# ScalarE takes the whole gathered row out of PSUM, and messages, sums and additions run one unit later

## The diff under test

ScalarE copies all 81 columns of the gathered row to SBUF (`taken`), and the message reads them there instead of in PSUM; a PSUM buffer is released by that copy instead of by the message. ScalarE's gate for two units back now stands before the copy of the present unit; before, the gate for one unit back stood at the end of the unit. VectorE forms the message three units back (before: two), TensorE sums four units back (before: three), and VectorE adds five units back (before: four). The end of the stage is rewritten to match.

```diff
-    fj, prod = [take(U0, G) for _ in range(Q0)], [take(U0, G) for _ in range(2)]
+    taken, prod = [take(U0, TW) for _ in range(Q0)], [take(U0, G) for _ in range(2)]
+    hj, fj = [a[:, :, 0:H + 1] for a in taken], [a[:, :, H + 1:TW] for a in taken]
...
# ScalarE
                         q = h * Q0 + k
+                        if not before(q, 2):
+                            gate(q - 2, o if k >= 2 else (o + 3) % 4, (k + 3) % Q0)
                         act.wait_ge(hm_ready, q + 1)
                         if not before(q, Q0):
-                            act.wait_ge(prod_ready, q - (Q0 - 1))
-                        nc.scalar.copy(fj[k], hm[(o + k) % 2][:, :, H + 1:TW]).then_inc(fj_ready, 1)
+                            act.wait_ge(msg_ready, q - (Q0 - 1))
+                        nc.scalar.copy(taken[k], hm[(o + k) % 2]).then_inc(hm_taken, 1)
...
-                    if main and not before(q, 1):
-                        gate(q - 1, o if k else (o + 3) % 4, (k + 4) % Q0)
...
# TensorE
                         if not before(q, 2):
-                            pe.wait_ge(msg_ready, q - 1)
+                            pe.wait_ge(hm_taken, q - 1)
...
-                        if not before(q, 3):
-                            spread(q - 3, o if k >= 3 else (o + 3) % 4, (k + 2) % Q0)
+                        if not before(q, 4):
+                            spread(q - 4, o if k >= 4 else (o + 3) % 4, (k + 1) % Q0)
...
# VectorE
-                nc.vector.tensor_tensor(msg[k], hm[(o + k) % 2][:, :, 0:H + 1], t[k], ALU.mult).then_inc(msg_ready, 1)
+                nc.vector.tensor_tensor(msg[k], hj[k], t[k], ALU.mult).then_inc(msg_ready, 1)
...
-                dve.wait_ge(fj_ready, q + 1)
+                dve.wait_ge(hm_taken, q + 1)
                 nc.vector.tensor_tensor(prod[i], ei, fj[k], ALU.mult).then_inc(prod_ready, 1)
...
                     build(h, o, k, w, b)
-                    if not before(q, 2):
-                        message(q - 2, o if k >= 2 else o1, (k + 3) % Q0)
+                    if not before(q, 3):
+                        message(q - 3, (k + 2) % Q0)
...
-                    if not before(q, 4):
-                        add(q - 4, o if k >= 4 else o1, (k + 1) % Q0, b if k >= 4 else b1)
+                    if not before(q, 5):
+                        add(q - 5, o1, k, b1)
```

More of the change, by code:

```diff
@@ L1826, in layer0 @@
         sem("const"), sem("short"), sem("fields"), sem("row_mm"), sem("row_copied"), sem("rows_out"), sem("fields_out"), sem("table"))
-    od_ready, os_ready, oh_ready, hm_ready, fj_ready, ei_ready = (
-        sem("od"), sem("os"), sem("oh"), sem("hm"), sem("fj"), sem("ei"))
+    od_ready, os_ready, oh_ready, hm_ready, hm_taken, ei_ready = (
+        sem("od"), sem("os"), sem("oh"), sem("hm"), sem("hm_taken"), sem("ei"))
     prod_ready, adapt_ready, adaptc_ready, t_ready, msg_ready = (
@@ L1989, in _ @@
             over_ticks(act, END, step)
+            gate(LAST - 2, (NH - 1) % 4, 3)
             gate(LAST - 1, (NH - 1) % 4, 4)
@@ L2076, in _ @@
             over_ticks(pe, END, step)
-            for q in range(LAST - 3, LAST):
+            for q in range(LAST - 4, LAST):
                 spread(q, (NH - 1) % 4, q % Q0)
@@ L2123, in nodes, with message @@
                     nc.vector.engine_nop().then_inc(tables_done, 1)
-            def message(q, o, k):
+            def message(q, k):
                 dve.wait_ge(t_ready, q + 1)
@@ L2209, in step @@
                     build(h, o, k, w, b)
-                    if not before(q, 2):
-                        message(q - 2, o if k >= 2 else o1, (k + 3) % Q0)
+                    if not before(q, 3):
+                        message(q - 3, (k + 2) % Q0)
                     if not before(q, 1):
                         product(q - 1, (k + 4) % Q0, (o + k + 1) % 2)
-                    if not before(q, 2):
-                        rest_of(q - 2, (k + 3) % Q0)
+                    if not before(q, 3):
+                        rest_of(q - 3, (k + 2) % Q0)
                     if not before(q, 1):
                         reduced(q - 1, (k + 4) % Q0, (o + k + 1) % 2)
-                    if not before(q, 2):
-                        low_part(q - 2, (k + 3) % Q0)
+                    if not before(q, 3):
+                        low_part(q - 3, (k + 2) % Q0)
                     if not before(q, 1):
                         adapted(q - 1, o if k >= 1 else o1, (k + 4) % Q0)
-                    if not before(q, 4):
-                        add(q - 4, o if k >= 4 else o1, (k + 1) % Q0, b if k >= 4 else b1)
+                    if not before(q, 5):
+                        add(q - 5, o1, k, b1)
                     if chunk and k in (2, 4):
@@ L2227, in _ @@
             o, b = (NH - 1) % 4, NT - 1
-            message(LAST - 2, o, 3)
             product(LAST - 1, 4, (LAST - 1) % 2)
-            rest_of(LAST - 2, 3)
             reduced(LAST - 1, 4, (LAST - 1) % 2)
-            low_part(LAST - 2, 3)
             adapted(LAST - 1, o, 4)
[L2234 to L2238, removed]
+            for k in (2, 3, 4):
+                message(LAST - Q0 + k, k)
+                rest_of(LAST - Q0 + k, k)
+                low_part(LAST - Q0 + k, k)
+            for k in range(Q0):
                 add(LAST - Q0 + k, o, k, b)
```

## What the kernel has to compute

```
h     = relu(layernorm(x))
gate  = silu(attr @ W1.T + b1) @ W2.T + b2                        # 48 per edge
adapt = sum(emb[z[src]] * (emb[z[dst]] @ adaptW.T))               # 32 products per edge
msg   = (gate + adapt) * h[dst] * (cut * mult[dst])               # 48 per edge
agg   = segment_sum(msg, src) / max(segment_sum(mult[dst], src), 1e-8)
x     = x + layernorm(h + agg)
```

## Where the time went without the edit

| what | value |
|---|---|
| time, median of 3 | 7620.07 us |
| profiled execution, its own time | 7610.7 us |
| its span | 7608.9 us |
| busy over the span: TensorE, VectorE, ScalarE, GpSimd | 62%, 66%, 15%, 58% |
| first and last message (line 2129) start at | 527.0 and 3004.0 us |
| ScalarE's copy of `fj` from PSUM (160 elements) | 0.292 us |
| ScalarE's silu from PSUM (512 elements) | 0.69 us |
| message on VectorE (245 elements, one operand in PSUM) | 0.413 us |

### Profiler output for the unedited kernel

How to read it: one execution, slowest core, us unless ns; L and a number is a source line. 1 busy time by engine, 2 the same in 40 slices (tenths; PEclk the granted TensorE clock), 3 DMA queues, 4 the chain that set the end, 5 groups by cost and what they waited for, 6 DMA issues and landing times. The chain is left out here.

```text
span 7608.9 us, 173252 instructions
## 1 busy us (share of the span) xinstructions
PE 4704.9 (62%) x56892; PEld 4096.4 (54%) x56895; DVE 4993.7 (66%) x13635; ACT 1171.9 (15%) x4073; POOL 4384.2 (58%) x5548
## 2 busy tenths in 40 slices
PE   0247666666666665777777779455555555557775
PEld 0125555555555554666666665454545545546665
DVE  9726666666666668899999992344444444449997
ACT  0014333333433333000000002000000000000000
POOL 5276666666666561355555550677777777764443
PEclk9995555555655555799999995555555555557777
DMA  9236566556655664233333321111111111113332
GB/s 403 80 104 206 190 193 195 190 191 196 197 191 189 192 194 160 102 119 119 119 119 119 118 86 63 24 20 20 20 20 20 20 20 20 20 47 124 122 123 84
DMA packets 450899, 901.39 MB, mean 118 GB/s; under 512 B 122550, under 2 KB 358102, under 8 KB 443766
## 3 DMA queue, kind: packets, MB, share of 16 engines
q1 hardware_dynamic: 337880, 734.51, 28.9%
q0 software_dynamic: 104992, 87.86, 5.7%
q10 hardware_dynamic: 7422, 71.72, 2.3%
HBM read 584.30 MB, written 309.44 MB: 117 GB/s over the span
## 5 line engine op out<-in xcount | busy, mean ns | idle before, releaser
L2250 POOL DMA_INDIRECT slots<-q_work x1616 | 1628.5, 1008 | 1110.1 <-DVE q_work L2104 608.2
L1148 POOL DMA_INDIRECT q_work<-table,q_row x1616 | 1534.4, 950 | 709.8 <-issue 492.2
L1225 PE MATMUL q_sum_ps<-q_work 128*128 128x48 f32 x4768 | 1051.5, 414 | 990.1 <-DVE q_acc L1169 990.1
L1225 PEld LDWEIGHTS q_sum_ps<-q_work 128*128 128x128 f32 x4768 | 1028.3, 332 | 1013.2 <-DVE q_work L1186 982.0
L2043 PE MATMUL z_hm_ps<-q_work 128*128 128x81 bf16 x7350 | 545.9, 257 | 812.0 <-DVE q_work L2129 798.2
L2043 PEld LDWEIGHTS z_hm_ps<-q_work 128*128 128x128 bf16 x7350 | 469.3, 133 | 852.1 <-issue 651.0
L2543 POOL TENSOR_TENSOR q_work<-q_work 128x144 f32<-128x144 f32 (+1 forms) x882 | 410.0, 465 | 885.2 <-DVE q_work L2496 885.2
L2455 PE MATMUL y_got_ps<-q_work 128*128 128x144 bf16 x9800 | 814.4, 236 | 157.5 <-DVE q_work L2487 151.3
L2455 PEld LDWEIGHTS y_got_ps<-q_work 128*128 128x128 bf16 x9800 | 665.6, 103 | 185.6 <-DVE q_work L2487 179.5
L2129 DVE TENSOR_TENSOR q_work<-z_hm_ps,q_work 128x245 f32<-128x245 f32 x490 | 202.1, 412 | 813.3 <-ACT q_work L1941 813.0
L1186 DVE TENSOR_SCALAR q_work<-q_iota,q_local,q_now 128x128 f32<-128x128 f32 x2384 | 654.0, 360 | 85.3 <-PE q_sum_ps L1225 58.0
(11 more groups left out here) (261 smaller groups left out, 7400.8 us busy)
## 6 DMA issues: line engine op xcount, KB each, us to landing
q_work<-slot_rows SPq DMA_DIRECT2D x294, 800.0 KB, 4.2
src_rows<-q_work SPq DMA_DIRECT2D x490, 160.0 KB
src_cols<-q_work SPq DMA_DIRECT2D x490, 160.0 KB
q_work<-src_cols SPq DMA_DIRECT2D x98, 800.0 KB, 4.4
q_work<-src_rows SPq DMA_DIRECT2D x98, 800.0 KB, 4.4
slots<-q_work ACTq DMA_DIRECT2D x50, 1400.0 KB, 36.1
q_work<-slots SPq DMA_DIRECT2D x98, 700.0 KB
q_work<-in_attr_q SPq DMA_DIRECT2D x202, 160.0 KB
```

What stands on the lines that cost most here:

```text
L1148: nc.gpsimd.indirect_dma_start(out=got[s][:, t, :], out_offset=None, in_=table, in_offset=bass.IndirectOffsetOnAxis(ap=row[s][:, t:t + 1], ...
L1225: mm = nc.tensor.matmul(sum_ps[:, :], onehot[:, t, :], got[s][:, t, :], start=(t == 0), stop=(t == T - 1))
L2250: nc.gpsimd.indirect_dma_start(out=dram.slots, out_offset=bass.IndirectOffsetOnAxis(ap=place[s][:, t:t + 1], axis=0), in_=edge[s % 2][:, t ...
```

## Measured

The edit saved 4.7% of the run time.

The changed kernel took 7262.48 us (median of four runs, 7256.10 to 7276.35) against 7622.71 us for the kernel before: ratio 0.9533, 95% interval 0.9512 to 0.9555. It is 360 us faster, inside the range of 7110 to 7330 us and 57 us above the predicted 7205.

What follows compares the result with a forecast made beforehand. Once the ring of waits breaks, GpSimd (21.0 us per half tile) and TensorE with VectorE (about 21) bound it; 22 us taken. Saving 4.3 us in 90 half tiles, 390 us, plus about 20 gives 7205 us, range 7110 to 7330.

Steps and rivals of the forecast that it cites:

- the ring: VectorE's message, TensorE's gather, ScalarE's copy and gate additions wait on each other in turn; waits near 500 us in 1,500 us.
- The slack: The change gives gates and messages one unit of slack, as part of breaking the cycle of waits; no separate size.
- The floor: In half tiles with chunks, GpSimd without its wait for VectorE needs 21.0 us each, the next limit; 22 us taken.
- the saving per half tile: From 26.3 to 22 us: 4.3 us saved in each of 90 half tiles that carry chunks, 390 us.
- the plain half tiles: The last half tiles, which carry no chunks: about 20 us saved.
- The rivals: Other outcomes: TensorE's clock rises, about 7120 us; or ScalarE's order closes its own cycle, 7757 us, slower at chance 0.04.
- TensorE's granted clock: If it rises from 0.57 with denser work, GpSimd's 21.0 us remains the limit, about 7120 us; no chance of its own.
- The way to a slower kernel: ScalarE's order closes its own cycle; the copy's extra 0.28 us hits all 490 units: +137 us, 7757 us; slower: 0.04.
- the larger copy: ScalarE's copy grows from 160 to 405 elements, estimated 0.57 us; hidden, since ScalarE is busy only 196 of 500 us.
- One step of the sum: TensorE sets three units with chunk work (3.9, 5.8, 4.6 us), VectorE two (about 3, 3.6 us): about 21 us together.
- this second limit: TensorE and VectorE, each setting some units of a half tile, together need about 21 us per half tile.

## Afterwards

### Why the prediction was right, and which term was mis-sized

**The main cause: the ring was opened by the early release of the PSUM buffer, and GpSimd's scatters then set the pace.** The prediction said that the ring of message, gather, copy and gate held the stage, since all its waits stood near 500 us in 1,500 us. It did: with the release by ScalarE's copy alone, and messages, sums and additions left in their places, the kernel took 7241.03 us against 7615.83 us for the kernel before, measured beside it: all of the gain. With the later message, sums and additions alone, and PSUM freed by the message, it took 8699.64 us.

**The slack was not needed.** The prediction counted one unit of slack for gates and messages as part of the remedy. The gates got none: in ScalarE's order the gate of a unit stood between the copies of the next unit and of the one after it, and still does. And without the extra unit for the messages VectorE waits for the gate at most 1.7 us at a time, and that kernel, at 7241.03 us, is no slower than the full change.

**The floor was named rightly.** The prediction put GpSimd's scatters next, at 21.0 us per half tile, and allowed 22. After the change GpSimd waits for VectorE 9.1 us in 1,500 us (305.4 before), and VectorE waits 556 us in all ahead of a chunk's records (175 before). With 14 of the 16 scatters per chunk the kernel took 6991.27 us, 271 us less than with 16, where the two scatters themselves and the gaps behind them make 272 us.

**The term that was mis-sized is the saving per half tile: 3.5 us instead of 4.3.** The period before was 25.95 us by the number of scatters, not 26.3, which had been taken from a count of waits; the period after was 22.45 us, not 22. The floor itself had moved: it had been read from a trace in which a scatter took 1.008 us, and after the change it took 1.060 us, 0.8 us more per half tile. GpSimd's pause after every 112 scatters, seven chunks, grew too, from 2.2 us to 4.9 us on average between 700 and 2200 us, another 0.4 us per half tile. It is not the turn of the loop, whose body holds four chunks: with 14 scatters per chunk the pause again came after 112. What causes it and made it longer stays open. Over 90 half tiles 3.5 us are 315 us where 390 had been forecast; the trace shows 300 us up to the last scatter. Part of this came back at the end, where the plain half tiles gave 40 us instead of 20.

**Why the scatters grew is settled in part.** The message used to read one operand in PSUM and now reads both in SBUF. While messages run, no scatter of the kernel before lasts over 1.63 us; after the change 66 last over 1.7 us, up to 1.95 us. With the message's product formed three times they last up to 2.61 us, longer by just the two products. The Trainium skill, SBUF — State Buffer, section "Who interferes with whom", says that a VectorE instruction with two SBUF inputs contends with a GpSimd instruction that reads SBUF; the trace agrees for these scatters. The same section infers that such an instruction does not hold up the making of DMA descriptors; the 1.94 and 2.61 us show that the scatter as a whole is held up, but no run here tells whether in reading its offsets, which lie in SBUF, or in making descriptors. The mean is not explained by that alone: with two more additions per unit, which read PSUM and SBUF, it rose to 1.096 us too, because more scatters fell onto the message: 34 of 418 between 1200 and 1800 us lasted over 1.6 us, against 17 of 430. Those 17 hold 15 of the 35 us by which the 430 exceed 0.97 us each; before, 369 scatters exceeded it by 10 us. So the long ones make at most two thirds of the growth. How much of it is the message's operands and how much is timing was not isolated: no run had the early release with a message that reads PSUM.

**The rivals.** TensorE's granted clock did rise with the denser work, from 0.57 to 0.72, between its levels of 1.2 and 2.4 GHz, and TensorE's busy time per half tile fell from 17.5 to 15.1 us (338 of 500 us at 25.95, 336 of 500 at 22.45). That the gain hangs on this is not borne out: with a matmul doubled in every half chunk TensorE was busy 376 instead of 336 of 500 us, 16.5 us per half tile, which gives back 1.4 of those 2.4 us, and the kernel took 7234.04 us, no longer than the full change. No run held the clock at its old level. The way to a slower kernel, the larger copy on the path of every unit, did not come about: the copy grew from 0.292 to 0.492 us (0.57 had been estimated), and ScalarE was still waiting for TensorE's gather 679 us in all.

**One step of the sum was too dear without harm.** The prediction let TensorE and VectorE alternate to about 21 us per half tile, with TensorE's times taken at the lower clock. With fewer scatters a half tile took 19.3 us at a granted clock of 0.77, so that this second limit lay lower; GpSimd's hid it.

### What to carry to other kernels

When a ring of waits goes through a PSUM buffer, look first for the reader that could free it early: a copy 0.2 us longer, which freed the buffer in place of the message, was worth 375 us here, and moving the message and what follows it to a later unit added nothing. Before counting what an open ring brings, take the busiest engine that stood outside it and work out its own period, its gaps included. Then allow for that period to grow: it was read while the engine had room, and moving an operand from PSUM to SBUF can lengthen another engine's instructions.

### What was not expected of the hardware

- Between 1200 and 1800 us a scatter of GpSimd takes 0.97 us when nothing disturbs it and up to 1.94 us when two VectorE instructions with both operands in SBUF (0.55 and 0.40 us) follow each other during it; with two more such instructions up to 2.61 us. The longest is thus about as long as the scatter and these instructions together. While the message still read PSUM, none of 369 scatters took over 1.52 us.
- GpSimd pauses after every 112 scatters, with 16 or 14 of them per chunk alike: 2.2 us in the kernel before, 2.1 to 7.4 us after. No run shows why.
- Denser work as such did not order the scatters' lengths: with VectorE busy 413 of 500 us (14 scatters per chunk) their mean was 1.046 us, with 360 of 500 us (the full change) 1.060 us.
- More work made the kernel no slower, and even 28 us faster, when it lay on TensorE: the scatters then took 1.041 us instead of 1.060 us, and 11 instead of 17 of those between 1200 and 1800 us lasted over 1.6 us. That such differences of 20 to 30 us come from how GpSimd's and VectorE's instructions fall in time fits these counts, and was not tested by itself.
